# Key weights prepared in three pieces, row rms moved to GpSimd, and a reordered start of a phasor-memory and ternary-FFN kernel

**Trace summary.** The page is one execution under the profiler, slowest core; times in us unless marked ns, Lnnn a source line. Parts: engine busy times, 40 slices in busy tenths (PEclk is TensorE's granted clock), DMA queues, the critical chain, the costliest instruction groups (busy, mean ns, idle before and its releaser), DMA issues.

```text
span 84.0 us, 1167 instructions; the slowest of 8 cores (82.3 to 84.0 us)
## 1 busy us (share of the span) xinstructions
PE 69.6 (83%) x341; PEld 49.3 (59%) x341; DVE 64.4 (77%) x142; ACT 47.4 (56%) x106; POOL 55.6 (66%) x61
## 2 busy tenths in 40 slices
PE   4999199749999959931999578999999999999930
PEld 1345186326667527621746365687759966999920
DVE  2199796939999899999989199479968998980070
ACT  4216949699228987951720458994896801770000
POOL 6640189970979999999328879964994999900000
PEclk9999999999999999996557999999999999999997
DMA  0449989300000000000000000000000000000004
GB/s 13 120 66 290 282 198 304 108 0 0 0 4 0 8 0 0 4 0 0 0 0 0 0 0 0 0 0 0 4 8 0 4 0 0 0 0 8 0 3 122
DMA packets 4167, 3.25 MB, mean 39 GB/s; under 512 B 320, under 2 KB 3392, under 8 KB 4160
## 3 DMA queue, kind: packets, MB, share of 16 engines
q1 hardware_dynamic: 4016, 3.15, 13.6%
q10 hardware_dynamic: 144, 0.02, 0.1%
HBM read 2.90 MB, written 0.26 MB: 38 GB/s over the span
## 4 chain that ended last, share of the span: by engine, by line
PE 44%; DVE 30%; DMA 9%; ACT 6%; issue 6%; DVEq 1%; ACTq 0%
PE psum L635 13%; PE psum L663 10%; PE psum L656 6%; DMA wk_in<-w_k_dram 5%; DVE assoc L343 4%; DVE psum L336 4%; DMA xt<-x_dram 4%; PE psum L723 3%; DVE assoc L347 3%; DVE turn_r L296 2%; DVE psum L306 2%; PE psum L691 2%; PE psum L717 2%; PE psum L739 2%; PE psum L682 2%
## 5 line engine op out<-in xcount | busy, mean ns | idle before, releaser
L254 POOL TENSOR_TENSOR assoc<-assoc,trig 128x1024 f32<-128x1024 f32 x7 | 16.6, 2372 | 5.7 <-DVE assoc L347 5.6
L242 POOL TENSOR_TENSOR turned<-pos_s,rot 128x512 f32<-128x512 f32 x8 | 10.6, 1323 | 4.6 <-DVE pos_s L322 4.6
L663 PE MATMUL psum<-assoc,wo 128*128 128x512 f32 x24 | 12.7, 658 | 0.0
L656 PEld LDWEIGHTS psum<-y,w_part 128*128 128x128 f32 x64 | 8.2, 194 | 3.2 <-issue 2.9
L343 DVE TENSOR_TENSOR_SCAN assoc<-psum,assoc 128x255 f32<-128x255 f32 x16 | 10.1, 671 | 0.0
L524 ACT ACTIVATE outer<-psum,rot 128x128 f32<-128x128 f32 x16 | 5.0, 361 | 7.2 <-PE psum L635 7.2
L306 DVE SCALAR_TENSOR_TENSOR psum<-psum,rot,outer 128x128 f32<-128x128 f32 x16 | 4.9, 354 | 5.0 <-ACT outer L524 4.3
L235 POOL TENSOR_TENSOR w_part<-wo,coef 128x512 f32<-128x512 f32 x8 | 8.3, 1043 | 0.0
L515 ACT ACTIVATE trig<-turn_r 128x512 f32<-128x512 f32 x8 | 5.0, 631 | 5.7 <-DVE turn_r L296 5.7
L656 PE MATMUL psum<-y,w_part 128*128 128x128 f32 x64 | 8.1, 275 | 0.0
L635 PE MATMUL psum<-xnT_hi,wv_hi 128*128 128x512 f32 x8 | 4.2, 530 | 4.7 <-DVE psum L336 4.7
(11 more groups left out here) (129 smaller groups left out, 171.5 us busy)
## 6 DMA issues: line engine op xcount, KB each, us to landing
wk_in<-w_k_dram SPq DMA_DIRECT2D x2, 256.0 KB, 6.6
wv_in<-w_v_dram SPq DMA_DIRECT2D x2, 256.0 KB, 5.5
wo<-w_o_dram SPq DMA_DIRECT2D x1, 512.0 KB, 6.4
wvt<-w_v_t_dram SPq DMA_DIRECT2D x1, 512.0 KB, 8.6
xt<-x_dram SPq DMA_DIRECT2D x1, 256.0 KB, 3.0
wu_in<-w_up_t_dram SPq DMA_DIRECT2D x1, 256.0 KB, 6.5
wd_in<-w_down_t_dram SPq DMA_DIRECT2D x1, 256.0 KB, 6.9
out_dram<-res SPq DMA_DIRECT2D x2, 128.0 KB, 2.2
```

The source lines that it names most:

```text
L242: nc.gpsimd.tensor_tensor(turned[:, :, :, :], pos_s[:, c % 2, :, :].unsqueeze(2).broadcast_to((P, 2, 2, NL)), chunk_rotors(c).unsqueeze(1) ...
L254: nc.gpsimd.tensor_tensor(rows, rows, trig[:, c % NT, :, :], ALU.mult).then_inc(s_aprobe, 1)
L656: last = nc.tensor.matmul(ps_parts[:, n * NL:(n + 1) * NL], w_part[:, c, n, :], y[:, c % NY, n // 2, :], start=(c == 0 and n == 0), stop=( ...
L663: last = nc.tensor.matmul(ps_proj, wo[:, c, :], assoc[:, c % NP, j, :, :].rearrange("p e l -> p (e l)"), start=(c == 0 and j == COS), stop ...
```

**Timings so far.**

- median of 3 runs: 88.89 us (85.46 to 88.98)
- the profiled execution: 85.74 us, span of its slowest core 84.0 us
- spans of the eight cores: 82.3 to 84.0 us
- TensorE matmul busy: 69.6 us (83%)
- VectorE busy: 64.4 us (77%)
- GpSimd busy: 55.6 us (66%)
- ScalarE busy: 47.4 us (56%)
- chain that ended last: PE 44%, DVE 30%, DMA 9%, ACT 6%, issue 6%

**Task.**

```python
# per core: x [512, 128]; Wk, Wv [128, 1024]; Wo [1024, 128]; w_up, w_down between 128 and 512
xn  = (x - mean(x)) / sqrt(var(x) + 1e-5)
k   = exp(1j * 10 * (xn @ Wk))                  # 16 heads x 64 channels = 1024 channels
v   = xn @ Wv
rot = exp(1j * t * freqs)                       # t = 0 .. 511
pos   = real(cumsum(v * rot) * conj(rot)) / sqrt(t + 1)
assoc = real(cumsum(v * conj(shift(k, 1))) * k) / sqrt(t + 1)
s = (gate[:, 0] * pos + gate[:, 1] * assoc) @ Wo

def ternary_linear(x, w):
    wt = sign(w) * (abs(w) > 0.5 * mean(abs(w)))
    return (x / (sqrt(mean(x * x)) + 1e-8)) @ wt.T

g = silu(ternary_linear(gelu(ternary_linear(xn, w_up)), w_down))
out = x + s * g
```

**Modification.** The high and low parts of the key weights are made in three pieces, of 1, 3 and 4 chunks, instead of two halves; the low part of the value weights has the same pieces. The first key product waits for the low part of the input only at its second matmul. The products that form the sums of `xn` are in two halves around `keys(1)`. The row rms of the normalized input, four small operations, is computed on GpSimd right behind `rstd`; before, its power was at chunk 1 on GpSimd and its other three operations at the end of chunk 2 on VectorE. The absolute values for the first group of rotors and the first key chunk move from ScalarE to VectorE. Two `rotor_r` operations go from the start to the end of chunk 0, and `part_weights(0)` goes behind the first probe. `outer_scaled(5)` goes between the second and third gelu, and second position sums of a chunk come before the projection of parts on TensorE. Two PSUM banks trade places among the rotor groups.

```diff
+PIECES = ((0, 1), (1, CB // 2), (CB // 2, CB))
...
+def pieces_for(c):
+    return sum(first <= c for first, _ in PIECES)
...
-        ps_turns = (ps_parts, ps_share, ps_proj)
+        ps_turns = (ps_share, ps_parts, ps_proj)
...
+        def piece(weights, n):
+            first, stop = PIECES[n]
+            return weights[:, first * P:stop * P]
...
-                pool.wait_ge(s_wvhi, n + 1)
-                nc.gpsimd.tensor_tensor(half_of(wv[1], n), half_of(wv_in, n), half_of(wv[0], n).bitcast(F32), ALU.subtract).then_inc(s_wvlo, 1)
+                pool.wait_ge(s_wvhi, (1, 1, 2)[n])
+                nc.gpsimd.tensor_tensor(piece(wv[1], n), piece(wv_in, n), piece(wv[0], n).bitcast(F32), ALU.subtract).then_inc(s_wvlo, 1)
...
+            def input_rms():
+                nc.gpsimd.tensor_tensor(sd, var, half, ALU.pow).then_inc(s_q, 1)
+                pool.wait_ge(s_rstd, 1)
+                pool.wait_ge(s_q, 1)
+                nc.gpsimd.tensor_tensor(rms, sd, rstd, ALU.mult).then_inc(s_q, 1)
+                pool.wait_ge(s_q, 2)
+                nc.gpsimd.tensor_tensor(rms, rms, rms_eps, ALU.add).then_inc(s_q, 1)
+                pool.wait_ge(s_q, 3)
+                nc.gpsimd.tensor_tensor(q, rms, neg_one, ALU.pow).then_inc(s_q, 1)
...
             pool.wait_ge(s_veps, 1)
             nc.gpsimd.tensor_tensor(rstd, var_eps, neg_half, ALU.pow).then_inc(s_rstd, 1)
+            input_rms()
             v_low(0)
+            v_low(1)
             pool.wait_ge(s_wo, 16)
             pool.wait_ge(s_coef, 3)
             lag_weights(0)
             lag_weights(1)
-            part_weights(0)
             for c in range(CB - 1):
                 probe_assoc(c)
+                if c == 0:
...
+                    part_weights(0)
                 for p in POSITION_AT[c]:
                     turn_back(p)
                     y_sum(p)
                     if p + 1 < CB:
                         part_weights(p + 1)
                 if c == 0:
-                    v_low(1)
-                if c == 1:
-                    nc.gpsimd.tensor_tensor(sd, var, half, ALU.pow).then_inc(s_sd, 1)
...
-                nc.vector.scalar_tensor_tensor(half_of(wk[1], n), half_of(wk_in, n), TURNS, half_of(wk[0], n).bitcast(F32),
+                nc.vector.scalar_tensor_tensor(piece(wk[1], n), piece(wk_in, n), TURNS, piece(wk[0], n).bitcast(F32),
...
-            def input_rms():
-                dve.wait_ge(s_sd, 1)
-                nc.vector.tensor_tensor(rms, sd, rstd, ALU.mult).then_inc(s_q, 1)
-                dve.wait_ge(s_q, 1)
-                nc.vector.tensor_scalar(rms, rms, RMS_EPS, None, ALU.add).then_inc(s_q, 1)
-                dve.wait_ge(s_q, 2)
-                nc.vector.reciprocal(q, rms).then_inc(s_q, 1)
...
+            def rotor_abs():
+                first, stop = ROTOR_GROUPS[0]
+                dve.wait_ge(s_rr, 1)
+                nc.vector.scalar_tensor_tensor(rot[:, COS, first:stop], rot_r[:, first:stop], -1.0, rot_r[:, first:stop], ALU.mult, ALU.max).then_inc(s_rabs, 1)
+            def key_abs():
+                dve.wait_ge(s_r, 1)
+                nc.vector.scalar_tensor_tensor(trig[:, 0, COS, :], turn_r[:, 0, :], -1.0, turn_r[:, 0, :], ALU.mult, ALU.max).then_inc(s_abs, 1)
...
-            for g in range(3):
-                rotor_turns(g)
+            rotor_turns(0)
+            rotor_turns(1)
             dve.wait_ge(s_rstd, 1)
             for r in range(R):
                 nc.vector.tensor_scalar(xn[:, r, :], xt[:, r, :], mean[:, r:r + 1], rstd[:, r:r + 1], ALU.subtract, ALU.mult).then_inc(s_xn, 1)
+            rotor_turns(2)
             rotor_r(0)
-            k_low(0)
             for e in (EVEN, ODD):
                 dve.wait_ge(s_xhi, e + 1)
                 nc.vector.tensor_tensor(tiles_of(xnT[1], e), ps_back[e][:, 0:2, :], tiles_of(xnT[0], e).bitcast(F32), ALU.subtract).then_inc(s_xlo, 1)
-            rotor_r(1)
-            rotor_r(2)
+            k_low(0)
+            rotor_abs()
+            k_low(1)
+            fraction(0)
+            key_abs()
             coefficients()
-            fraction(0)
+            bind_even(0)
+            fraction(1)
             dve.wait_ge(s_tr_pd, 1)
             nc.vector.tensor_copy(xpd[0][:, :], ps_pd).then_inc(s_pdhi, 1)
             dve.wait_ge(s_pdhi, 1)
             nc.vector.tensor_tensor(xpd[1][:, :], ps_pd, xpd[0][:, :].bitcast(F32), ALU.subtract).then_inc(s_pdlo, 1)
-            fraction(1)
-            bind_even(0)
...
-                    k_low(1)
+                    k_low(2)
+                    rotor_r(1)
+                    rotor_r(2)
                 if c == 1:
                     lag_low()
                 if c == 2:
                     threshold()
-                    input_rms()
...
-                act.wait_ge(s_wk[n], 16)
-                nc.scalar.activation(half_of(wk[0], n), half_of(wk_in, n), ACT.Copy, scale=TURNS).then_inc(s_wkhi, 1)
+                act.wait_ge(s_wk[n // 2], 16)
+                nc.scalar.activation(piece(wk[0], n), piece(wk_in, n), ACT.Copy, scale=TURNS).then_inc(s_wkhi, 1)
...
-                nc.scalar.activation(trig[:, n, COS, :], turn_r[:, c % 2, :], ACT.Abs).then_inc(s_abs, 1)
+                if c:
+                    nc.scalar.activation(trig[:, n, COS, :], turn_r[:, c % 2, :], ACT.Abs).then_inc(s_abs, 1)
...
             nc.scalar.activation(warm[:, :], warm[:, :], ACT.Sin)
-            for g in range(3):
-                rotor_n(g)
+            rotor_n(0)
+            rotor_n(1)
             k_high(0)
-            rotor_abs(0)
             for e in (EVEN, ODD):
                 act.wait_ge(s_tr_xn, e + 1)
                 nc.scalar.copy(tiles_of(xnT[0], e), ps_back[e][:, 0:2, :]).then_inc(s_xhi, 1)
+            k_high(1)
             v_high(0)
+            whole(0)
             rotor_trig(0)
-            whole(0)
             key_trig(0)
             whole(1)
-            act.wait_ge(s_rot, 1)
+            rotor_n(2)
+            whole(2)
+            key_trig(1)
             outer_scaled(0)
-            key_trig(1)
-            whole(2)
-            k_high(1)
+            k_high(2)
...
-                    for r in range(R):
-                        hidden(r)
+                    hidden(0)
+                    hidden(1)
+                    outer_scaled(POSITION_AT[4][0])
+                    hidden(2)
+                    hidden(3)
...
-                if c + 1 < CB and POSITION_AT[c + 1]:
+                if c + 1 < CB and c != 3 and POSITION_AT[c + 1]:
...
-            def split_product(out, w, data, c, high, low):
-                pe.wait_ge(high, 2 * c // CB + 1)
+            def split_product(out, w, data, c, high, high_count, low, data_low=None, data_low_count=0):
+                pe.wait_ge(high, high_count)
                 for n, (w_part, x_part) in enumerate(((0, 0), (0, 1), (1, 0))):
+                    if x_part and data_low_count:
+                        pe.wait_ge(data_low, data_low_count)
                     if w_part:
-                        pe.wait_ge(low, 2 * c // CB + 1)
+                        pe.wait_ge(low, pieces_for(c))
                     last = nc.tensor.matmul(out, w[w_part][:, c * P:(c + 1) * P], data[x_part][:, :], start=(n == 0), stop=(n == 2))
                 return last
 
             def keys(c):
                 need(pe, s_r, c)
-                split_product(ps_k, wk, xnT, c, s_wkhi, s_wklo).then_inc(s_k, 1)
+                split_product(ps_k, wk, xnT, c, s_wkhi, pieces_for(c), s_wklo, s_xlo, 2 if c == 0 else 0).then_inc(s_k, 1)
 
             def values(c):
                 need(pe, s_aodd, c)
-                split_product(ps_v, wv, xnT, c, s_wvhi, s_wvlo).then_inc(s_v, 1)
+                split_product(ps_v, wv, xnT, c, s_wvhi, 2 * c // CB + 1, s_wvlo).then_inc(s_v, 1)
...
+            def sums_of_tiles(a):
+                early, late = ((1, 2), (0, 3))[a]
+                for tile, signs in ((early, signed[:, 0:2, :]), (late, signed[:, 1:3, :])):
+                    last_product = nc.tensor.matmul(ps_pd[:, a * L:(a + 1) * L], xn[:, tile, :], signs.rearrange("p s l -> p (s l)"), start=(tile == early), stop=(tile == late))
+                return last_product
...
-            pe.wait_ge(s_xlo, 2)
+            pe.wait_ge(s_xhi, 2)
             keys(0)
-            for a, (early, late) in enumerate(((1, 2), (0, 3))):
-                for tile, signs in ((early, signed[:, 0:2, :]), (late, signed[:, 1:3, :])):
-                    last_product = nc.tensor.matmul(ps_pd[:, a * L:(a + 1) * L], xn[:, tile, :], signs.rearrange("p s l -> p (s l)"), start=(tile == early), stop=(tile == late))
-            last_product.then_inc(s_tr_pd, 1)
-            keys(1)
+            sums_of_tiles(0)
             pe.wait_ge(s_rx, 4)
             values(0)
+            keys(1)
+            sums_of_tiles(1).then_inc(s_tr_pd, 1)
+            keys(2)
             value_sums(0)
-            keys(2)
             for c in range(CB):
...
+                if c == 1:
```

(21 more changed lines are left out.)

**After the run.** New time over old: 0.9719, so faster.

| | before | after |
|---|---|---|
| median | 87.33 us (85.46 to 88.98, 4 runs) | 83.22 us (83.02 to 83.35, 4 runs) |
| the profiled execution | 85.74 us | 83.22 us |
| span of the slowest core | 84.0 us | 81.5 us |
| spans of the eight cores | 82.3 to 84.0 us | 80.6 to 81.5 us |

The ratio is 0.9719, 95% interval 0.9674 to 0.9764: 2.8% faster, about 2.4 us. The ratio compares fast runs alone: two of the four runs of before, 88.98 and 88.89 us, were slow ones and are not in it, so the gain it gives is smaller than the medians suggest.

What follows compares the result with a forecast made beforehand. VectorE paces the chunks until about 40 us, the first product waiting on a serial head; from about 50 us TensorE is nearly full. 0.7 + 2.0 + 0.9 = 3.6 us off 85.74 gives 82.1; predicted 82.3 us, range 80.3 to 85.2.

Steps and rivals of the forecast that it cites:

- the start: Head before the first key product: chunk 0 scan about 1.7 us earlier, of which 0.7 us survives the end of chunk 0.
- the row rms: End of chunk 2: rms operations hold VectorE before the next bind; on GpSimd they delay nothing, which removes 2.0 us.
- the two rotor remainders: Two rotor operations, 1.01 us, leave the head and come back on VectorE at the end of chunk 0.
- the smaller weight piece and the later wait: Head: front weight piece costs about a quarter, first matmul doesn't wait for the low input; 1.0 us off.
- The term for chunk 3: Position sums ahead of parts and a shorter wait bring outer scaling up to 2 us forward; 0.9 us counted.
- The dense part: From about 50 us TensorE is nearly full and inherits its start time, so reaching it earlier is what counts.

Runs made afterwards that it cites:

- the first four experiments: Kernel before with rms moved (84.59 us) or gap zero-filled (ratio 0.9995); changed kernel with rms back (85.00 us) or scaled weights ahead of first probe (82.66 us).

**Why the prediction was right in direction and too high in size.**

The forecast was 82.3 us, counted from the profiled 85.74 us: a gain of 3.4 us, from terms of 0.7 us for the start, 2.0 us for the row rms and 0.9 us for chunk 3. Measured were 83.22 us and a ratio of 0.9719, about 2.4 us. The time lies in the forecast range, 80.3 to 85.2 us. But beside the median of before that stood with the forecast, 88.89 us, 82.3 us is a gain of 6.6 us, more than twice the measured one.

**The main cause of the gain is the row rms leaving VectorE.** In the changed kernel with the rms alone put back the ratio to before was 0.9939; with it moved it was 0.9719. That is 2.2%, about 1.9 us. The prediction had 2.0 us for it, from the wait between the last position scan and the next bind. This step was right. (The bind is the VectorE operation that multiplies a chunk's values into its keys; its start marks how far the kernel has come.) In the changed kernel the way from the bind of chunk 2 to that of chunk 3 takes 6.27 us on every core, with the rms alone put back 7.73 us, and before 8.2 us on four cores and 7.7 us on the other four. What it did not say is why three operations on four columns last that long: they wait for GpSimd. The addition took 1.2 us and ended 0.02 to 0.04 us behind a GpSimd multiplication that ran beside it, on every core. The Trainium skill, "SBUF — State Buffer", section "Who interferes with whom", says that VectorE and GpSimd share a port pair, that it is held for a whole instruction, and that the later one is blocked; the trace agrees: the multiplication on the same four columns took 0.67 us while a GpSimd probe ended, and 0.15 us on cores where the probe was over.

**The step that failed is the start.** The prediction let the scan of chunk 0 begin 1.7 us earlier, charged 1.0 us at the end of chunk 0 for the two rotor remainders moved there, and kept a gain of 0.7 us. Measured, the bind of chunk 1 starts 0.95 us later than before on core 3, 0.94 us later on core 0, and 0.54 us later in the mean of the eight cores. The scan itself starts 0.60 us earlier on both of these cores, and the end of chunk 0 costs 1.54 us more. The parts, on core 0:
- From the first transpose to the end of the first key product it was 2.44 us before (8.16 to 10.60 us) and is 2.21 us now (8.69 to 10.90 us), 0.2 us of gain and not the 1.0 us that were taken off for the smaller weight piece and the later wait. The key weights were not the only thing in front: TensorE first waits for the high part of the input and then again for the low part. Core 3, from whose rows the 1.0 us was taken, gained 0.9 us here (3.11 to 2.22 us). It was the exception: its key weights became ready last, 1.06 us later than on core 0, and seven cores of before took 2.44 to 2.67 us for this way.
- The first transpose comes behind 24 warming products, and these end at different times: the first transpose starts at 7.95 to 9.05 us over the cores of before and at 8.29 to 9.13 us over those of the changed kernel, 0.53 us later on core 0. VectorE's free time in the head lies ahead of that point.
- Counted from the first transpose the scan of chunk 0 starts 1.1 us earlier (10.23 before, 9.10 us now), not 1.7; so it does on six cores, and core 3 alone gained 1.8 us.
- From there to the bind of chunk 1 it takes 6.85 in place of 5.31 us. Of the difference, 0.93 us are the two rotor remainders, as predicted; 0.60 us are not. The low part of the key weights runs against the scaled weights that the change put behind the first probe on GpSimd, and takes 1.26 in place of 0.67 us. With these weights ahead of the probe again it took 0.67 us on all cores, the bind of chunk 1 came 0.6 us sooner after that of chunk 0, and the kernel took 82.66 us, a ratio of 0.9663.

**The term for chunk 3 was sized for another cause.** It was 0.9 us, for an earlier outer scaling and part of a lower clock. Measured between the binds of chunks 3 and 4 it is 1.60 us on core 3, 0.34 us on core 0 and 1.89 us on core 1, the largest. The difference between the cores is the clock: before, TensorE stood still for 3.14 us at the end of chunk 2, and behind it core 3 worked at 0.56 to 0.67 of full clock from 38 to 47 us, core 0 at 0.61 only to 42 us. With that gap filled by products of zeros the clock stayed at 1.00 there on all cores. What a low clock costs there also depends on the order of the work: with the rms back on VectorE and the rest changed, the clock fell in the same place (0.66 to 0.77 from 38 to 43 us), and the way from bind to bind took 9.77 us all the same. Which part of the rest hides it is not separated. The prediction did not see the next gap. With the rms moved alone, the gap at the end of chunk 2 was 1.2 us, and the clock fell behind a gap of 1.87 us in chunk 3 instead, so that the kernel took 84.59 us, a ratio of 0.9876. The new order of the position sums splits that idle time into 1.25 and 0.98 us, and no core lost the clock there. Between the binds of chunks 4 and 6 every core takes 16.7 us with the new order (the changed kernel, and one with the old start), and 17.8 to 18.0 us with the old one (the rms moved alone, and the changed kernel with the old order): 1.1 us. That it is the clock and not the order itself is shown inside one kernel, that with the first gap filled, which has the old order and the same gap of 1.87 us: 17.9 to 18.0 us on the three cores on which the clock fell behind it, 16.8 us on the five on which it did not. The prediction had the new order as a way to scale earlier and not as one to keep the clock. The Trainium skill, "TensorE: Matmul & The Clock Gate", section "What's actually happening", tells that the clock has two levels, 1.2 and 2.4 GHz, and follows how busy the engine has been. The granted clock of 0.50 behind the gap, with 0.63 against 0.39 us for the same product, agrees.

So, by the ratios, the rms alone gave 1.1 us, all the rest alone 0.5 us, and both together 2.4 us: 0.8 us more than their sum (the intervals of the three ratios leave this uncertain by about 0.5 us). The rms makes the room, and the new order lets TensorE use it at full clock.

**The dense part** carried the gain to the end as predicted: core 3 is 2.67 us ahead at the bind of chunk 6, and its span is 2.5 us shorter.

**What stays open** is the worth of the new start. It sets back the bind of chunk 3 by 0.9 us on a core whose clock is full (36.52 to 37.42 us on core 0). But with the old start some cores had the clock at 0.79 from 18 to 26 us, 10 of the 32 in four kernels, and on them chunk 1 took 7.45 in place of 6.51 us; with the new start none of 32 lost it behind the gaps there. The slowest core reached the bind of chunk 3 at 38.26 us with the rms moved alone and at 37.86 us in the changed kernel, one execution of each. With the old start beside the rest of the change the kernel took 84.09 us, a ratio of 0.9803 (0.976 to 0.9846), but there the clock was at 0.81 for 6 us on four cores and for 15 us on the other four, so the new start cannot be priced by it.

**What to carry to other kernels.**

Where a tiny VectorE operation lasts far longer than its work (1.2 us for four columns here), ask whether it waits for GpSimd: add its start and its length, look for the GpSimd operation that ends there, and move either one. Ahead of a stretch that TensorE fills, look at how its idle time is spread: at equal idle time, gaps of 1.25 and 0.98 us kept the full clock on all 16 cores of two kernels, and gaps of about 0.35 and 1.87 us lost it on all 16 cores of two others. Neither is a rule: in the kernel with the first gap filled, five of eight cores kept the clock behind the same 1.87 us, and with the old start a gap of 1.14 us lost it on 10 of 32 cores. Filling one gap, or closing it, can move the fall to the next one, so check every core and every gap and not only the one that shows now.

**What the runs showed that was not expected.**

- A gain can depend on the core: in the kernel before, the same gap of 3.14 us was followed by 10.11 us between the binds of chunks 3 and 4 on core 0, 11.36 us on core 3 and 11.66 us on core 1 of one execution, against 9.77 us on every core of the changed kernel. The time is that of the slowest core, so it is set by the worst one.
- Whether the same gap brings the clock down went with when it came. In the four kernels with the old start, the ten cores that lost the clock behind the gap of 1.14 us had their first transpose at 8.57 to 9.05 us. The 22 that kept it had theirs at 7.78 to 8.28 us or at 9.26 to 9.37 us. So a kernel can lose or keep the clock by the luck of its start; what sets it is not shown.
- The granted clock has also been at 0.81 over a whole stretch, on all eight cores of two kernels: the changed one with the old order in chunk 3, and the one with the old start and the rest changed. Core 4 of the latter by stretch:

```profile
32.00:38.00 6.00, 5.03 (x21) 0.81 0.02 4
```

  The Trainium skill, "TensorE: Matmul & The Clock Gate", section "Seeing it yourself", names a current limit that takes a whole die to 13/16, 81.2% of the clock, once three of its cores run dense matmuls. The value agrees. The whole die agrees in part: in the kernel with the old start each die went back up together, within about 1 us (at about 34 and 43 us), but in the other one cores 0 and 1 were back at full clock at 28 us and cores 2 and 3 of the same die at 33 us. These two kernels ran on another chip than the first four experiments, none of whose cores shows it; why it came there is not shown.
- The end of the warming products varied by 1.1 us between the cores of one execution, and the first transpose behind them with it (7.95 to 9.05 us). The 24 products start at 1.24 us on every core and last 379 to 634 ns each (median 379 ns on core 3 of before, 556 ns on core 6); from 5 to 6 us core 3 worked on six of them, core 6 on four. The granted clock reads 1.00 over that whole stretch, so it doesn't show this.
